# Entry of a masked attention layer: how its factor tables are stored and loaded, and how its accumulator is read

## The diff under test

The factors go to two DRAM tensors, `i_dram` and `j_dram`, in which each head has its 12 rows in the order that the matmuls want, repeated pieces repeated. Twelve stores on two queues (SyncE and ScalarE) take the place of one. A table of a pair of heads and bank is then filled by one load of 12 rows; the loads for q = 1 to 3 are grouped, `j_table` in one load a group. SyncE issues the rows of visit 0 and eight code tiles first, then the tables of `i` for q = 0, the rows of visit 1 and the other tables; ScalarE issues `j_table` for q = 0. The accumulator is read bank by bank, one in each of the two steps of tile 1 (before: both banks in the first step of tile 2), and TensorE waits for each bank by itself.

```diff
--- before.py
+++ after.py
@@ -79,8 +79,9 @@
 T_TILES = 4
 SLOTS1 = 3
 BEHIND = 3
-READ_AT = 2
-TABLE_LOADS = 48
+READ_AT = 1
+TABLE_LOADS = (8, 4 * (QUADS - 1) + 4)
+FACTOR_STORES = 12
 
 
 class Shared:
@@ -101,7 +102,8 @@
     g.c_dram = dram("c_rows", (KH, N), F32)
     g.acc_dram = dram("acc_t", (VISITS, P, PAIRS, IB1), F32)
     g.r0_dram = dram("r0_rows", (2, NT // 2, H, P), F32)
-    g.pieces_dram = dram("piece_rows", (KIND_TABLES, PIECES, H, N), BF16)
+    g.i_dram = dram("i_rows", (H, ROWS_OF, N), BF16)
+    g.j_dram = dram("j_rows", (H, ROWS_OF, N), BF16)
 
     with ctx:
         def sb(name, shape, dt, stack=ctx):
@@ -719,6 +721,18 @@
             tiles = min(BANK // (2 * wide), 8)
             return [(odd, t, min(tiles, NT // 2 - t)) for t in range(0, NT // 2, tiles) for odd in range(2)]
 
+        def store_factors(eng, dst, table, groups):
+
+            for row, piece, count, copies in groups:
+                at = (table * PIECES + piece) * H
+                src = pieces_t[at:at + count * H, :]
+                if copies > 1:
+                    rows = dst[:, row:row + copies, :]
+                    src = src.unsqueeze(1).to_broadcast([H, copies, N])
+                else:
+                    rows = dst[:, row:row + count, :].rearrange("h p n -> p h n")
+                eng.dma_start(rows, src).then_inc(g.pieces_stored, 16)
+
         @block.gpsimd
         def _(pool):
             pool.memset(x1_one[:, :, F - 1:F], 1.0).then_inc(ones_set, 1)
@@ -732,12 +746,13 @@
             sp.wait_ge(r0_copied, 1)
             sp.dma_start(g.r0_dram.rearrange("m t h i -> (t h) m i"), r0_t[:]).then_inc(g.rows_stored, 16)
             sp.wait_ge(pieces_copied, PB)
-            sp.dma_start(g.pieces_dram.rearrange("a b h n -> (a b h) n"), pieces_t[:]).then_inc(g.pieces_stored, 16)
+            store_factors(sp, g.i_dram, 0, ((0, 0, 1, 3), (3, 1, 1, 2), (5, 2, 1, 1)))
+            store_factors(sp, g.i_dram, 2, ((6, 0, 1, 3), (9, 1, 1, 2), (11, 2, 1, 1)))
             sp.wait_ge(flag_set, 1)
 
             def program(kinds):
                 sp.wait_ge(g.rows_stored, 16)
-                sp.wait_ge(g.pieces_stored, 16)
+                sp.wait_ge(g.pieces_stored, 16 * FACTOR_STORES)
 
             when_general(sp, g, program)
 
@@ -928,6 +943,9 @@
                 act.wait_ge(pieces_turned, n + 1)
                 nc.scalar.activation(pieces_t[:, n * 2 * BANK:(n + 1) * 2 * BANK], turned[:, n, :],
                                      ACT.Copy).then_inc(pieces_copied, 1)
+            act.wait_ge(pieces_copied, PB)
+            store_factors(act, g.j_dram, 1, ((0, 0, 3, 1), (3, 0, 2, 1), (5, 0, 1, 1)))
+            store_factors(act, g.j_dram, 3, ((6, 0, 3, 1), (9, 0, 2, 1), (11, 0, 1, 1)))
             act.wait_ge(flag_set, 1)
 
             def program(kinds):
@@ -1064,7 +1082,7 @@
     off_kind, codes, x_w, u_sb = general.off_kind, general.codes, general.x_w, general.u_sb
 
     codes_in = [sem(f"codes_in{n}") for n in range(CODE_TILES)]
-    tables_in = [sem(f"tables_in{q}") for q in range(QUADS)]
+    tables_in = [sem(f"tables_in{n}") for n in range(2)]
     rows_in = [sem(f"rows_in{n}") for n in range(2)]
     xw_ready, base_ready = sem("xw_ready"), sem("base_ready")
     filled, rectified, topped = sem("filled"), sem("rectified"), sem("topped")
@@ -1114,6 +1132,25 @@
                 with eng.Fori(0, VISITS) as v:
                     visit(v, ())
 
+        def groups_of(first, last):
+
+            loaded = tables_in[0] if last == 1 else tables_in[1]
+            return [(e, c, slice(SPAN * (2 * e + c), SPAN * (2 * e + c) + ROWS_OF), slice(first, last), loaded)
+                    for e in range(2) for c in range(2)]
+
+        def load_i_table(eng, first, last):
+
+            rows = g.i_dram.rearrange("(q e) r (b c i) -> e c r q b i", e=2, c=2, i=BANK)
+            for e, c, at, q, loaded in groups_of(first, last):
+                for one in range(first, last):
+                    eng.dma_start(i_table[at, one, :, :], rows[e, c, :, one]).then_inc(loaded, 16)
+
+        def load_j_table(eng, first, last):
+
+            rows = g.j_dram.rearrange("(q e) r n -> e r q n", e=2)
+            for e, c, at, q, loaded in groups_of(first, last):
+                eng.dma_start(j_table[at, q, :], rows[e, :, q]).then_inc(loaded, 16)
+
         @block.sync
         def _(sp):
             def program(kinds):
@@ -1155,22 +1192,6 @@
                     sp.wait_ge(codes_loaded[n], 16 * (VISITS * kinds * STEPS + 1))
 
             def merged():
-                def load_tables(q):
-
-                    for e in range(2):
-                        h = 2 * q + e
-                        for c in range(2):
-                            at = SPAN * (2 * e + c)
-                            for left, right, row in ((0, 1, at), (2, 3, at + PRODUCTS)):
-                                for piece, first, m in ((0, 0, 3), (1, 3, 2), (2, 5, 1)):
-                                    src = g.pieces_dram[left, piece, h:h + 1, :].rearrange(
-                                        "o (b c i) -> o b c i", c=2, i=BANK)[:, :, c, :]
-                                    sp.dma_start(i_table[row + first:row + first + m, q, :, :],
-                                                 src.to_broadcast([m, NBM, BANK])).then_inc(tables_in[q], 16)
-                                for first, m in ((0, 3), (3, 2), (5, 1)):
-                                    sp.dma_start(j_table[row + first:row + first + m, q, :],
-                                                 g.pieces_dram[right, 0:m, h, :]).then_inc(tables_in[q], 16)
-
                 def load_rows(v):
                     q, b = visits[v]
                     for e in range(2):
@@ -1187,15 +1208,15 @@
                                  g.codes_dram[jt * P:(jt + 1) * P, b * IBM:(b + 1) * IBM]
                                  ).then_inc(codes_in[n % CODE_TILES], 16)
 
-                sp.wait_ge(g.pieces_stored, 16)
-                load_tables(0)
                 sp.wait_ge(g.rows_stored, 16)
                 load_rows(0)
                 for n in range(CODE_TILES):
                     load_codes(n)
+                sp.wait_ge(g.pieces_stored, 16 * FACTOR_STORES)
+                load_i_table(sp, 0, 1)
                 load_rows(1)
-                for q in range(1, QUADS):
-                    load_tables(q)
+                load_i_table(sp, 1, QUADS)
+                load_j_table(sp, 1, QUADS)
                 for n in range(CODE_TILES, TILES1):
                     v, jt = divmod(n - CODE_TILES, NT)
                     if jt == 0 and 2 <= v + 1 < len(visits):
@@ -1279,18 +1300,20 @@
 
             def merged():
 
-                def read_sums(v):
-
-                    q, b = visits[v]
-                    act.wait_ge(multiplied, 2 * NT * (v + 1))
-                    if v >= 2:
+                act.wait_ge(g.pieces_stored, 16 * FACTOR_STORES)
+                load_j_table(act, 0, 1)
+
+                def read_sums(v, c):
+
+                    act.wait_ge(multiplied, 2 * NT * (v + 1) - 1 + c)
+                    if v >= 2 and c == 0:
                         act.wait_ge(g.sums_out[v % 2], 16 * (v // 2))
-                    nc.scalar.activation(acc_sb[:, v % 2, :], acc.rearrange("p c k -> p (c k)"),
+                    nc.scalar.activation(acc_sb[:, v % 2, c * BANK:(c + 1) * BANK], acc[:, c, :],
                                          ACT.Copy).then_inc(acc_read, 1)
 
                 def store_sums(v):
                     q, b = visits[v]
-                    act.wait_ge(acc_read, v + 1)
+                    act.wait_ge(acc_read, 2 * v + 2)
                     dst = g.acc_dram[b // 2 * GROUPS + q // 2, :, q % 2, b % 2 * IBM:(b % 2 + 1) * IBM]
                     act.dma_start(dst, acc_sb[:, v % 2, :]).then_inc(g.sums_out[v % 2], 16)
 
@@ -1309,16 +1332,17 @@
                     act.wait_ge(filled, s + 1)
                     half = slot[s % SLOTS1].rearrange("p c k -> p (c k)")
                     nc.scalar.activation(half, half, ACT.Relu, scale=-1.0).then_inc(rectified, 1)
-                    if v >= 1 and jt == READ_AT and e == 0:
-                        read_sums(v - 1)
-                    if v >= 1 and jt == READ_AT + 2 and e == 0:
+                    if v >= 1 and jt == READ_AT:
+                        read_sums(v - 1, e)
+                    if v >= 1 and jt == READ_AT + 1 and e == 1:
                         store_sums(v - 1)
                     at, rest = divmod(s % per_pair, per_pair // (2 * NT))
                     if q + 1 < QUADS and rest == 2:
                         if at == 0 and q >= 1:
                             act.wait_ge(multiplied, per_pair * q)
                         weigh(q + 1, at)
-                read_sums(len(visits) - 1)
+                for c in range(2):
+                    read_sums(len(visits) - 1, c)
                 store_sums(len(visits) - 1)
 
             either(act, g, program, merged)
@@ -1412,8 +1436,8 @@
```

(8 more changed lines are left out.)

## What the kernel has to compute

```python
S1 = jnp.einsum('id,kdh->ikh', Q, A1)
S2 = jnp.einsum('jd,kdh->jkh', K, A2)
kidx = jnp.clip(edges, 0, nb - 1)
e = S1[rows[:, None], kidx] + S2[rows[None, :], kidx]
valid = (edges >= 0)[..., None]
e = jnp.where(valid, jax.nn.leaky_relu(e, negative_slope=NEG_SLOPE), 0.0)
attn = jax.nn.softmax(e, axis=1)
out = jnp.einsum('ijh,jhd->ihd', attn, Vh).reshape(n, h * d)
return out @ Pw + Pb
```

## Baseline

| | us |
|---|---|
| median of 3 runs | 2118.38 (2115.31 to 2121.39) |
| the profiled execution, its own time | 2117.26 |
| its span | 2115.5 |
| PE busy | 1892.1 (89%) |
| DVE busy | 1757.8 (83%) |
| ACT busy | 1406.2 (66%) |
| POOL busy | 1137.5 (54%) |
| the store of the factors issued | 445.70 |
| first matmul of layer 1 | 474.12 |
| first product into the accumulator | 491.20 |

### One profiled run, no edit

One profiled execution on the slowest core, in us unless ns is written; L12 is line 12 of the kernel. 1 busy time (PEld: TensorE's weight loads), 2 busy tenths in 40 slices (PEclk: granted clock), 3 DMA queues, 4 the chain that ended last, 5 costly groups with the idle time before them and its releaser, 6 DMA issues.

```text
span 2115.5 us, 28647 instructions
## 1 busy us (share of the span) xinstructions
PE 1892.1 (89%) x10817; PEld 558.6 (26%) x10817; DVE 1757.8 (83%) x1454; ACT 1406.2 (66%) x1502; POOL 1137.5 (54%) x1045
## 2 busy tenths in 40 slices
PE   5999999715699999999999999999999999999973
PEld 3333333611122222222222222222222222222233
DVE  4989888533589898988989898988989898898968
ACT  2988988213477777777777776777777676676720
POOL 0000000004477777767777776777777777777720
PEclk9999999556799999999999999999999999999998
DMA  7878772013121312122121212122121212211142
GB/s 228 280 258 284 253 259 84 1 35 79 55 71 52 75 48 73 48 73 60 59 75 48 73 48 73 49 69 67 56 74 48 73 48 74 58 63 53 48 134 55
DMA packets 176620, 193.69 MB, mean 92 GB/s; under 512 B 20482, under 2 KB 137218, under 8 KB 176130
## 3 DMA queue, kind: packets, MB, share of 16 engines
q1 hardware_dynamic: 152032, 165.90, 25.5%
q10 hardware_dynamic: 24450, 25.96, 3.6%
HBM read 164.68 MB, written 27.13 MB: 91 GB/s over the span
## 4 chain that ended last, share of the span: by engine, by line
PE 69%; SPq 4%; DVE 3%; issue 1%; ACT 1%; DMA 1%; DVEq 0%
PE l_ps L1445 49%; PE l_ps L1421 15%; PE l_ps L1431 4%; SPq L1168 2%; SPq L1171 1%; DVE o L1546 1%; DVE y L1585 1%; ACT acc_sb L1288 1%; SPq L1186 0%; DMA sums_in<-acc_t 0%; PE fin_ps L1536 0%; ACT l_ps L1311 0%; SPq L1178 0%; DMA acc_t<-acc_sb 0%; DVE t_tile L1376 0%
## 5 line engine op out<-in xcount | busy, mean ns | idle before, releaser
L1376 DVE COPY_PREDICATED t_tile<-code_tile,l_ps 128x1024 f32<-128x1024 int8 x1024 | 1339.3, 1311 | 232.7 <-PE l_ps L1431 91.0
L1231 POOL TENSOR_SCALAR t_tile<-r_rows_sb,tau_f 128x1024 f32<-128x1024 f32 x1024 | 1131.2, 1117 | 476.2 <-PE l_ps L1445 406.7
L1311 ACT ACTIVATE l_ps<-l_ps 128x1024 f32<-128x1024 f32 x1024 | 1031.9, 1008 | 484.9 <-PE l_ps L1421 482.2
L1445 PE MATMUL l_ps<-t_tile,xw_pair 128*64 128x512 f32 x4096 | 1132.9, 632 | 29.3 <-ACT acc_sb L1288 27.8
L1421 PE MATMUL l_ps<-i_table,j_table 12*128 12x512 bf16 x2048 | 403.0, 391 | 74.7 <-DVE t_tile L1376 45.2
L1431 PE MATMUL l_ps<-i_table,j_table 6*128 6x512 bf16 x2048 | 403.1, 390 | 3.3 <-ACT l_ps L1311 3.2
L1421 PEld LDWEIGHTS l_ps<-i_table,j_table 12*128 12x128 bf16 x2048 | 96.4, 91 | 928.9 <-DVE t_tile L1376 484.6
L1445 PEld LDWEIGHTS l_ps<-t_tile,xw_pair 128*64 128x64 f32 x4096 | 206.1, 136 | 268.2 <-issue 234.3
L724 POOL MEMSET x_one<- 128x32 f32 x1 | 0.2, 151 | 368.4 <-POOLq L443 368.4
L526 ACT ACTIVATE code_t<-tp 128x2048 int8<-128x2048 bf16 x64 | 120.2, 1878 | 37.4 <-PE tp L589 34.7
L495 DVE SCALAR_TENSOR_TENSOR t<-code_t,dense 128x1024 f32<-128x1024 int8 x96 | 114.5, 1220 | 31.8 <-ACT code_t L526 31.5
(11 more groups left out here) (160 smaller groups left out, 476.7 us busy)
## 6 DMA issues: line engine op xcount, KB each, us to landing
raw<-in_adj SPq DMA_DIRECT2D x32, 2048.0 KB, 9.2
code_tile<-codes_t SPq DMA_DIRECT2D x512, 128.0 KB, 2.3
codes_t<-code_t ACTq DMA_DIRECT2D x64, 256.0 KB, 4.3
r_rows_sb<-r_rows SPq DMA_DIRECT2D x32, 512.0 KB, 10.3
acc_t<-acc_sb ACTq DMA_DIRECT2D x16, 512.0 KB, 2.6
sums_in<-acc_t SPq DMA_DIRECT2D x16, 512.0 KB, 5.8
xT_sb<-in_xT SPq DMA_DIRECT2D x1, 1024.0 KB, 15.7
out_nodes<-o SPq DMA_DIRECT2D x2, 512.0 KB, 3.8
```

Source lines behind the costliest of these rows:

```text
L1231: nc.gpsimd.tensor_scalar(t_tile[:, n % T_TILES, e, :], r0_rows[:, v % 2, e, :], NEVER, g.tau_f[:, jt, h:h + 1], ALU.min, ALU.max).then_in ...
L1311: nc.scalar.activation(half, half, ACT.Relu, scale=-1.0).then_inc(rectified, 1)
L1376: nc.vector.copy_predicated(t_tile[:, n % T_TILES, e, :], code_tile[:, n % CODE_TILES, :], slot[s % SLOTS1].rearrange("p c k -> p (c k)")) ...
L1445: last = nc.tensor.matmul(acc[e * F:(e + 1) * F, c, :], xw_pair[:, q % 2, jt, e, :], t_tile[:, n % T_TILES, e, c * BANK:(c + 1) * BANK], s ...
```

## Measured

The edit saved 3.9% of the run time.

| | before | after |
|---|---|---|
| median, us | 2119.26 (2115.31 to 2121.39, 4 runs) | 2034.97 (2033.06 to 2038.55, 4 runs) |
| the profiled execution's span | 2115.5 | 2034.7 |
| issue of the stores of factors begins | 445.70 | 448.73 |
| first load of layer 1 issued | 453.18 | 465.56 |
| first select | 487.60 | 492.71 |

The ratio is 0.9606, 95% interval 0.9585 to 0.9627: 84 us faster. The spans differ by 80.8 us, and the table says where: 33.2 us up to the first read, 46.3 us in the fourteen visits after it, 1.6 us in the last.

What follows compares the result with a forecast made beforehand. The prediction took layer 1's steady part as bound by TensorE at 1.40 us a step. Entry 51 us and accumulator's read 15 us made 66 us: 2118 - 66 = 2052 us, range 2040 to 2065 us.

Steps and rivals of the forecast that it cites:

- the read: Accumulator's read between visits: read a bank at a time and one tile earlier, it was to give 15 us back.
- the 27.8 us of wait: TensorE's total wait for the accumulator's read between visits in the kernel before, nearly 2 us each.
- about 1 us a visit: At the split read, ScalarE, with two half reads and a weighing on top of its rectifications, late by about 1 us.
- the wait in the entry (3.5 us): VectorE's 34.1 us wait for the ninth code tile; 3.5 us of low clock behind it was to go too.
- The start of layer 1: At the entry, the first select was to come at about 473 us instead of 487.6 us, 15 us earlier.
- about 2 us on each queue: At the entry, time added by the twelve stores, so that rows and codes go out at about 455 us.
- the prediction had left 6 us: At the entry, codes issued by 467 us, four table loads following, and the first select at about 473 us.
- The second wait: VectorE's wait for the ninth code tile was to go, giving 33 us, and 3.5 us of low clock with it.
- the 35 us of the forecast: At the entry, rows and codes out at about 455 us and the remaining loads, some 16 issues, done near 490 us.
- the 500 us: At the entry, the time, about 500 us, at which the ninth code tile would be wanted.
- the two terms of the entry: First select 15 us earlier, and the ninth tile's wait gone: 33 us plus 3.5 us of low clock; 51 us together.

## Looking back

### Why the prediction was wrong

The direction was right. The size was not: 66 us were forecast, 2052 us, and 84 us came, 2035 us. Two terms of the sum were off, in opposite directions, so that the total missed by 17 us where the read by itself missed by 33. That it came so near is luck.

**The main cause of the outcome** has two parts. The larger is the read of the accumulator bank by bank, one tile earlier: alone on the old kernel it made it 52 us faster (ratio 0.9765). The other is that 192 small table loads on SyncE became 20 large ones (and four on ScalarE), so that SyncE reaches the ninth code tile at 501.7 us instead of 544.8 us and VectorE's 34.1 us wait is gone: stores and loads alone gave 32 us (0.9853).

**The read was sized at 15 us and gave 48 us by the traces.** The prediction took the 27.8 us of wait and set about 1 us a visit against it for ScalarE. That delay is 0.2 to 0.5 us at thirteen of the fifteen boundaries and 1.4 us at two, about 7 us in all, and the pause itself gave 22 us. What the sum left out was the clock: behind the 2 us pause TensorE's granted clock fell, 0.72 over the 6 us behind one of them, and twelve of fourteen full visits took 93.8 to 95.3 us, where the two others took 92.3 us. With matmuls that nobody reads put into the pause of the old kernel, and the wait for the read left as it was, the visits took 92.3 us (93.1 us twice) and the kernel 29 us less. That shows that the engine's standing still brought the low clock, 26 us of it by the trace. The same loss was seen and counted in the prediction for the wait in the entry (3.5 us), but not for the fifteen small pauses. The Trainium skill, in "TensorE: Matmul & The Clock Gate", section "What's actually happening", says that "the default state is throttled, and activity releases the throttle"; the run with the filled pause agrees, with a granted clock of 1.00 over the visits where the old kernel had 0.98.

**The start of layer 1 was forecast 15 us earlier and came 5 us later**: the first select ran at 492.7 us, before at 487.6 us, and 473 us were forecast. 3 us of the miss lie ahead of the stores, where kernels with the single store differ as much among themselves (it went out at 445.7 to 449.6 us). The step that failed is "about 2 us on each queue" for the twelve stores: six stores took 11.5 us to issue on SyncE and 10.5 us on ScalarE, where the single store took 0.34 us. The first load of layer 1 went out 16.8 us behind the start of the stores instead of 7.5, so the stores cost 9.4 us. The eight code loads, now with ScalarE's table loads beside them, took 14.0 us to issue instead of 10.7; with the table loads of both queues moved ahead of them they took 10.4 us. From the last of them to the first select the prediction had left 6 us, and it took 12.0 us, as the first matmul waited until 490.2 us for the tables behind them. In the windows of after, the stores keep about half of the transfer engines busy:

```profile
455.00:460.00 5.00, 0.00 (x0) 0.00 (x0) 0.00 (x0) 0.00 (x0) 0.00 (x0) 0.50 0.48 120
```

where the windows of before have this for the single store of 96 partitions:

```profile
446.00:448.00 2.00, 0.00 (x0) 0.00 (x0) 0.00 (x0) 0.00 (x0) 0.00 (x0) 1.00 0.82 209
```

The Trainium skill, in "DMA: Bandwidth & Descriptors", section "Why a DMA increments its semaphore by 16 and not by 1", says that a transfer is spread over the largest number of engines up to 16 that divides the slowest dimension on both sides. By that rule, for eight of the twelve stores that dimension is the 8 heads, so each would use 8 engines; for the other four it is two or three pieces on the DRAM side, so each would use 2 or 3. The share of 0.48 agrees with at most half of the engines at work. That this spreading is why the issue was slow is not shown: no run changed the stores alone.

**The second wait was forecast to vanish, and did in the changed kernel's trace, in part by luck.** From the first select to the first read it took 135.5 us before and 97.2 us after: 38.3 us less, where the prediction had 36.5 us. The credit to fewer issues holds: rows and codes ahead of the tables, with small loads kept, changed nothing (ratio 0.9996), and the old order with the large loads was as fast as the change (0.961 against 0.9606). What the prediction left out is the landing. The ninth tile's load was issued 36 us behind the first load of layer 1, close to the 35 us of the forecast (455 to 490 us), but behind the large loads it took 15.0 us to land, at about 516.7 us, where before it took 2.6 us. VectorE wanted the tile at about 519.8 us, so that the wait stayed away by 3 us, and only because layer 1 had started late and its first steps ran slowly until about 508 us. In two other kernels with the same large loads the first select came at 491.7 and 488.3 us, the first steps were slow only until about 500 us, and VectorE waited 3.7 and 4.1 us for this tile. By the same 51 us from the first load to the landing, a first load at 455 us brings the tile at about 506 us, some 6 us behind the 500 us at which the prediction wanted it (an estimate), so the two terms of the entry could not both come in full.

So the entry gave 33 us where 51 were forecast, and the read 48 us where 15 were.

### What to carry to other kernels

A short pause of TensorE that comes back at every boundary is to be priced with the clock behind it: look at the durations of the same matmul behind the pause, and compare boundaries with and without slow ones. Where many small loads stand ahead of a load in a ring of buffers, what counts is when the next buffer's load is issued, and the order of the ones in front may be worth nothing. An earlier start moves forward the time at which that buffer is wanted, so the two savings are to be counted together. Splitting one store of all partitions into several of few partitions is not free at the issuing queue.

### What the hardware showed

- Pauses of about 2 us were followed by slow matmuls, at twelve of the fourteen boundaries between full visits, in a stretch where TensorE was otherwise busy without a gap. Matmuls that only filled the pause made the kernel 29 us faster.
- The low clock does not follow each pause alike. Two pauses of the same 2 us had no slow matmuls behind them. And with the read split, where TensorE waits 1.04 us for ScalarE at a change of the pair of heads, slow matmuls followed once in the old kernel with the split read alone and twice in the changed kernel with its first tables ahead (visits of 93.2 and 93.1 us), and in the changed kernel itself never (91.7 us).
- The same eight code loads took 10.7, 10.8 and 10.7 us to issue in three kernels with the small tables ahead of them, 11.4 us with only the rows ahead, 14.0 and 14.2 us in the two kernels with six stores ahead on the same queue and four table loads beside them, and 10.4 us with four table loads of each queue ahead. The median issue of one code load over the kernel before is 0.33 us.
- A code load issued behind the large table loads took 15.0 to 16.7 us to land in three kernels. Behind the small ones, in the kernel before, it took 2.6 us.
